# Residual addition of an eight-core transformer layer: from VectorE to a ScalarE copy and an accumulating transfer

### What is the reference?

```python
xn = layernorm(x)                                  # x: 4096 x 1024 on each core
k, r = xn @ Wk.T, xn @ Wr.T                        # v = r
att = (sigmoid(r) * wkv_scan(w, u, k, r)) @ Wo.T   # recurrence over time
h = silu(xn @ (wg/127).T) * (xn @ (wu/127).T)      # hidden 3072
ffn = h @ (wd/127).T
out = x + att + ffn
```

### What was edited?

ScalarE copies the PSUM tile into `xres` in place of VectorE's addition, after the store that used the buffer has landed. GpSimd then issues a transfer that reads the tile of x from HBM and adds it to the buffer, and SyncE stores after that transfer has landed. The separate loads of x tiles into `xres` are gone, and TensorE waits for the copy (`s_add`) where it waited for the addition (`v_add`).

```diff
 # SyncE
-                def res_load(i):
-                    t0, c0 = out_rows(i)
-                    if i >= NXR:
-                        sy.wait_ge(sem[f"st{i % NXR}"], 16 * (i // NXR))
-                    sy.dma_start(out=xres[i % NXR],
-                                 in_=x_hbm[t0:t0 + D, c0:c0 + 512]).then_inc(sem[f"xr{i % NXR}"], 16)
                 def out_store(i):
                     t0, c0 = out_rows(i)
-                    sy.wait_ge(sem["v_add"], i + 1)
+                    sy.wait_ge(sem[f"xr{i % NXR}"], 16 * (i // NXR + 1))
                     sy.dma_start(out=out_hbm[t0:t0 + D, c0:c0 + 512],
                                  in_=xres[i % NXR]).then_inc(sem[f"st{i % NXR}"], 16)
-                    if i + 3 < 8 * NCH:
-                        res_load(i + 3)
...
 # GpSimd, after all its weight loads
+                for i in range(8 * NCH):
+                    t0, c0 = out_rows(i)
+                    gp.wait_ge(sem["s_add"], i + 1)
+                    gp.dma_start(out=xres[i % NXR], in_=x_hbm[t0:t0 + D, c0:c0 + 512],
+                                 accum_op=Alu.add).then_inc(sem[f"xr{i % NXR}"], 16)
...
 # TensorE, out_unit (and the first quad of a pair: 8 * c)
-                        te.wait_ge(sem["v_add"], i - 1)
+                        te.wait_ge(sem["s_add"], i - 1)
...
 # ScalarE
+                def out_copy(i):
+                    if i >= NXR:
+                        sc.wait_ge(sem[f"st{i % NXR}"], 16 * (i // NXR))
+                    sc.wait_ge(sem["t_out"], i + 1)
+                    sc.copy(out=xres[i % NXR], in_=ps_o[i % 2]).then_inc(sem["s_add"], 1)
...
                         if 1 <= c < NCH - 1:
                             att_exp(a)
+                        if g >= 1:
+                            out_copy(8 * c + g - 1)
                         if here:
                             ln_xt(l)
                     if 1 <= c < NCH - 1:
                         att_rec(G * (c + 2) - 1)
+                    out_copy(8 * c + 7)
...
 # VectorE
-                def res_add(i):
-                    ve.wait_ge(sem[f"xr{i % NXR}"], 16 * (i // NXR + 1))
-                    ve.wait_ge(sem["t_out"], i + 1)
-                    ve.tensor_add(xres[i % NXR], xres[i % NXR], ps_o[i % 2]).then_inc(sem["v_add"], 1)
...
-                        if g >= 1:
-                            res_add(8 * c + g - 1)
...
-                    res_add(8 * c + 7)
```

More of the change, by code:

```diff
@@ L107, in build_nc @@
                  "s_sil", "s_rstd", "s_xt", "s_ev", "s_es", "s_ek", "s_rec", "s_cp", "s_sq",
-                 "v_bn", "v_nb", "v_ev", "v_nm", "v_h", "v_zA", "v_den", "v_op", "v_add", "v_cc", "v_hq", "v_s", "v_t"]
+                 "v_bn", "v_nb", "v_ev", "v_nm", "v_h", "v_zA", "v_den", "v_op", "s_add", "v_cc", "v_hq", "v_s", "v_t"]
         names += [f"ldc{i}" for i in range(R)] + [f"ldb{i}" for i in range(R + 2)] + [f"wb{i}" for i in range(R)]
@@ L243, in _ @@
                 sy.dma_start(out=tft, in_=tf_hbm).then_inc(sem["io_tf"], 16)
-                for i in range(3):
-                    res_load(i)
                 def row_load(n):
@@ L424, in quad @@
                     if k == 0:
-                        te.wait_ge(sem["v_add"], 8 * c)
+                        te.wait_ge(sem["s_add"], 8 * c)
                     product(bank_w[0], a[:, 0, 1, :], b21, True, True)
```

### What did one profiled run look like?

How to read it: one execution, slowest core, us unless ns; L and a number is a source line. 1 busy time by engine, 2 the same in 40 slices (tenths; PEclk the granted TensorE clock), 3 DMA queues, 4 the chain that set the end, 5 groups by cost and what they waited for, 6 DMA issues and landing times.

```text
span 1297.5 us, 18534 instructions; the slowest of 8 cores (1295.8 to 1297.5 us)
## 1 busy us (share of the span) xinstructions
PE 1270.1 (98%) x5862; PEld 578.2 (45%) x5920; DVE 912.4 (70%) x1473; ACT 511.4 (39%) x874; POOL 35.0 (3%) x70
## 2 busy tenths in 40 slices
PE   4999999999999999999999999999999999999998
PEld 2444444444444444444444444444444444444443
DVE  5666666625897777787888777687888777767721
ACT  5555455412325444432333444433342444442200
POOL 0111112000000000000000000000000000000000
PEclk9999999999999999999999999999999999999999
DMA  9799989993534322475444232268353423213121
GB/s 230 151 182 182 221 184 174 184 253 106 122 98 114 98 76 87 146 152 140 115 114 127 85 98 84 79 163 179 97 128 109 125 78 98 92 55 98 51 81 57
DMA packets 80015, 162.70 MB, mean 125 GB/s; under 512 B 31664, under 2 KB 34736, under 8 KB 79792
## 3 DMA queue, kind: packets, MB, share of 16 engines
q1 hardware_dynamic: 45216, 130.05, 33.1%
q0 software_dynamic: 9360, 25.17, 13.5%
q10 hardware_dynamic: 25344, 6.29, 2.8%
HBM read 146.81 MB, written 33.55 MB: 139 GB/s over the span
## 4 chain that ended last, share of the span: by engine, by line
PE 89%; DVE 5%; DVEq 3%; issue 2%; ACT 1%; DMA 0%; ACTq 0%; SPq 0%
PE ps L384 28%; PE ps_o L462 21%; PE ps L374 14%; PE ps L378 14%; PE ps_o L469 7%; PE ps_o L384 5%; DVE work L698 1%; DVEq L705 1%; DVEq L693 1%; DVE work L706 1%; DVEq L711 1%; DMA x_all<-x_tm 0%; DVE work L696 0%; DVE kmax L684 0%; DVEq L665 0%
## 5 line engine op out<-in xcount | busy, mean ns | idle before, releaser
L462 PE MATMUL ps_o<-wd_bf,h_act 128*128 128x512 bf16 x1489 | 338.5, 379 | 2.5
L462 PEld LDWEIGHTS ps_o<-wd_bf,h_act 128*128 128x128 bf16 x1536 | 150.3, 98 | 181.2
L374 PE MATMUL ps<-xn,ring 128*128 128x512 f16 x896 | 213.3, 381 | 3.1 <-ACT xn L538 3.0
L378 PE MATMUL ps<-xn,ring 128*128 128x512 f16 x896 | 212.6, 380 | 0.0
L569 ACT COPY work<-ps 128x512 f32<-128x512 f32 x216 | 126.3, 586 | 177.9 <-PE ps L384 172.0
L543 ACT ACTIVATE work<-work 128x512 f32<-128x512 f32 x64 | 40.3, 630 | 263.4 <-DVE work L712 263.2
L374 PEld LDWEIGHTS ps<-xn,ring 128*128 128x128 bf16 (+1 forms) x896 | 87.7, 98 | 109.2 <-issue 5.2
L378 PEld LDWEIGHTS ps<-xn,ring 128*128 128x128 bf16 (+1 forms) x896 | 88.0, 98 | 106.8 <-issue 1.9
L384 PE MATMUL ps<-x_all,work 128*128 128x512 f16 x576 | 130.7, 379 | 1.5 <-ACT work L569 1.5
L469 PE MATMUL ps_o<-wo_bf,outp 128*128 128x512 bf16 x501 | 120.0, 379 | 0.6
L766 DVE TENSOR_TENSOR work<-work,ps 128x512 f32<-128x512 f32 x144 | 98.4, 683 | 16.5 <-ACT work L569 16.3
(11 more groups left out here) (76 smaller groups left out, 1186.7 us busy)
## 6 DMA issues: line engine op xcount, KB each, us to landing
ring<-kr_bfd SPq DMA_DIRECT2D x48, 512.0 KB, 4.5
ring<-gu_bfd SPq DMA_DIRECT2D x48, 512.0 KB, 4.3
xres<-x_tm SPq DMA_DIRECT2D x64, 256.0 KB, 4.5
out_tm<-xres SPq DMA_DIRECT2D x64, 256.0 KB, 4.5
x_all<-x_tm SPq DMA_DIRECT2D x28, 512.0 KB, 7.4
ring<-w_gu POOLq DMA_DIRECT2D x24, 512.0 KB, 10.5
gu_bfd<-ring SPq DMA_DIRECT2D x24, 512.0 KB, 7.9
outp<-gu_bfd SPq DMA_DIRECT2D x24, 512.0 KB, 5.0
```

Source lines behind the costliest of these rows:

```text
L374: ins = te.matmul(bank(kind, idx, 0), w[:, gc * D:(gc + 1) * D], xn[c % 2][:, gc, :], start=(gc == 0), stop=(gc == G - 1))
L378: ins = te.matmul(bank(kind, idx, 1), w[:, C + gc * D:C + (gc + 1) * D], xn[c % 2][:, gc, :], start=(gc == 0), stop=(gc == G - 1))
L462: te.matmul(ps_o[i % 2], h_act[c % 2][:, hg * TC + tt * D:hg * TC + (tt + 1) * D], wd_bf[:, half, hg * 512:(hg + 1) * 512], start=(hg == 0 ...
```

### How fast was the old version?

| what | before |
|---|---|
| time, median of 3 runs | 1299.14 us |
| span of the profiled execution, slowest core | 1297.5 us |
| spans of the eight cores | 1295.8 to 1297.5 us |
| granted TensorE clock, every core | 1.000 |
| PE busy | 1270.1 us (98%) |
| DVE busy | 912.4 us (70%) |
| ACT busy | 511.4 us (39%) |
| res_add, L801, 64 times | 43.9 us, 687 ns each |
| share of PE, DVE and DVE's queue in the chain that ended last | 89%, 5%, 3% |

### What did the forecast say?

TensorE was taken to bound the kernel wherever the change acts. From 1299.1 us, less 0.5 for freed VectorE time, plus 5.5 at the end and 1 for delayed loads, came 1305 us, 8 in 10 between 1300 and 1315.

### What happened to the run time?

The kernel needs nearly the same time, 0.48% more.

The kernel after the change takes 1305.29 us (median of 4 runs, 1304.58 to 1305.42) against 1299.14 us before: 6.15 us more, ratio 1.0048 with a 95% interval of 1.0035 to 1.006. The spans of the eight cores are 1301.6 to 1303.7 us (before: 1295.8 to 1297.5 us). VectorE's busy time fell from 912.4 to 873.3 us, ScalarE's rose from 511.4 to 543.1 us.

What follows compares the result with a forecast made beforehand.

Steps and rivals of the forecast that it cites:

- Freed VectorE time is worth 0.5 us: Wherever the change acts, taking 64 additions of 0.69 us from VectorE frees time nothing waits for, credited with 0.5 us.
- TensorE does not see the copies: Over the output tiles, ScalarE's 64 copies of about 0.59 us each finish within an output unit, so TensorE should not wait.
- The buffers' round fits: In chunks 0 and 7, copy and transfers of 0.6 + 6 + 4.5 us fit the four buffers' 27.6 us.
- the slower end that I feared: Chunks 0 and 7 and tail: accumulating transfers of some 27 us give about 1344 us; slower by over 2% had 0.09.
- SyncE's queue delays the third quad's rows, 1 us over three pairs: Before each pair of chunks, SyncE waits for the last accumulation, issuing these loads some 8 us later; 1 us added.
- The tail: 5.5 us, all of it the accumulating transfer: At the kernel's end, a whole accumulating transfer precedes the last store, taken as 5.5 us, all exposed.

### Why was the prediction right in its sum and incomplete in its tail?

The main cause of the 6.15 us: the program ends only when GpSimd's closing drain ends (the DRAIN instruction with which each engine's program closes), and the change moved GpSimd's last transfer from the first fifth of the kernel to behind its last matmul. The drain ran from 1295.0 to 1303.5 us on the slowest core, 2.5 us past the landing of the last store. With the last of 64 tiles alone put back to VectorE's addition the kernel took 1298.3 us; with an idle GpSimd transfer added to that, for which nothing waits, 1306.6 us, though its last store landed at 1296.9 us.

- *Freed VectorE time is worth 0.5 us.* Right that it is next to nothing; the 0.5 us itself is too small to be told from noise. 39 us of VectorE's busy time went (912.4 to 873.3 us), and the kernel with 63 of 64 tiles in the new form ran at 0.9994 of the time before (0.9984 to 1.0003). TensorE was busy 98% of the span, and of its waits 16.1 us lie in the first transposes, ahead of every output tile.
- *TensorE does not see the copies.* Right: they take 0.585 us, and TensorE's waits in the quads were 1.1 us, before 1.5 us.
- *The buffers' round fits.* Right, with less room than I gave it in one place: the estimate was 11 us for copy, transfer and store against 27.6 us. The accumulating transfer landed in 3.8 us in the median, but in up to 12.6 us in chunk 0, where GpSimd's last weight loads were still moving. On the slowest core TensorE never waited for one of the new copies, and the slower end that I feared, 1344 us by transfers of some 27 us, did not come about.
- *SyncE's queue delays the third quad's rows, 1 us over three pairs.* The delay is real and I made it too large: over three pairs and eight cores the loads were issued at most 3.6 us later than on the same core before, not 8 us (on core 7, first pair: 393.92 us instead of 391.91 us), and VectorE used the rows at 403.74 us where it had at 403.57 us, in both cases held by TensorE and not by the load. It cost nothing.
- *The tail: 5.5 us, all of it the accumulating transfer.* This is the term with the wrong content. The series grew by less than that: the last store landed at 1301.0 us instead of 1297.3 us, 3.7 us later (3.5 us in the mean of the eight cores). From the copy's end to the store's issue it took 4.4 us (3.8 us of them the transfer from issue to landing), while the copy was 0.1 us shorter than the addition, and the store landed some 0.5 us faster than on the core compared. I stopped at the store. What came behind it, another 2.5 us of GpSimd's drain, I did not have in the sum; 3.7 + 2.5 = 6.2 us, near 5.5 + 1 - 0.5 = 6 us only because one omission and two oversized terms cancelled. That the sum came so close is luck.

The two parts do not simply add as causes. The drain covers the series: it waits for the same transfer to land at 1298.9 us and then needs 4.6 us more, while the store needs 2.1 us. Without any GpSimd transfer at the end, but with a second transfer in series from SyncE's queue, the kernel took 1301.3 us; that is what a series costs by itself when the transfer is a plain one from that queue (it loaded x into a spare buffer, and x is left out of that one tile). The accumulating transfer cannot simply be moved there: the Trainium skill ("DMA: Bandwidth & Descriptors", section "SWDGE vs HWDGE vs iDMA") lists accumulation during a transfer as possible from GpSimd alone; no run here tried another queue.

That the drain is more than a wait for the landing is shown too: when GpSimd first waited for its transfer and only then drained, the drain still took 4.97 us on every core, and the time stayed at 1305.4 us. A late GpSimd transfer that adds nothing gave 1305.5 us, so accumulation is not what makes it long. In every other run with a train of such transfers, one per tile, the drain ended 4.6 to 4.7 us after the last one had landed; with only one transfer in more than 1000 us it was 2.7 to 2.8 us, and what sets that part stays open.

### What carries over to other kernels?

Work taken from an engine that nothing waits for was worth nothing that could be told from noise here, though it was 39 us; look at what stands behind the last matmul instead. There a longer step lengthens the kernel unless a still longer one covers it, and the program ends not with the landing of the last store but with the last engine's closing drain, so ask for the drains of the line that closes the block. Keep GpSimd's queue out of the last microseconds: here its last transfer could come one tile earlier at no measurable cost, and one tile later it cost 0.4 to 0.5%.

### What did the runs show that was not expected?

- GpSimd's closing drain is long after its transfers: 4.97 us on all eight cores with its last transfer already landed, 8.2 to 9.7 us when it began with that transfer's issue and others had come shortly before. SyncE's took 7 ns, beginning after its store had landed.
- Begun at the issue, it ended 4.6 to 4.7 us after the last transfer had landed wherever others had come shortly before, whether the landing itself took 3.6 or 5.0 us.
- It was shorter, 6.4 to 7.1 us from the issue and 2.7 to 2.8 us from the landing, when GpSimd had issued only one transfer in more than 1000 us. What sets that part was left open.
- An accumulating transfer occupied GpSimd for 0.87 us at issue, a plain one of the same size for 0.57 us.
